# A rotary embedding's half swap moved from DMA to VectorE, with new instruction orders on every queue

## The diff under test

The 32 swapping DMAs and their semaphores go. `rotate_b` reads one half of the partitions of `biased`, multiplies it by the sine table on the same partitions, and writes to the other half of `swapped`, once per half. Since the table's sign then sits on the other half, `rotate_sum` subtracts.

```diff
         @block.sync
-            def swap_halves(V, i):
-                sp.wait_ge(qk_biased, 4 * (V - NG) + i + 1)
-                for half in range(2):
-                    lo, hi = half * (P // 2), (1 - half) * (P // 2)
-                    sp.dma_start(swapped[lo:lo + P // 2, i], biased[hi:hi + P // 2, i]).then_inc(swap_in[i], 16)
...
         @block.vector
             def rotate_b(V, i):
-                dve.wait_ge(swap_in[i], 32 * (V - NG) + 32)
-                half = swapped[:, i].rearrange("p (h t) -> p h t", h=2)
-                dve.tensor_tensor(half, half, rope(1), ALU.mult).then_inc(rot_b_done, 1)
+
+                dve.wait_ge(qk_biased, 4 * (V - NG) + i + 1)
+                for half in range(2):
+                    lo, hi = half * (P // 2), (1 - half) * (P // 2)
+                    last = dve.tensor_tensor(swapped[lo:lo + P // 2, i].rearrange("p (h t) -> p h t", h=2),
+                                             biased[hi:hi + P // 2, i].rearrange("p (h t) -> p h t", h=2),
+                                             rope_sb[hi:hi + P // 2, 1].unsqueeze(1).to_broadcast([P // 2, 2, T]), ALU.mult)
+                last.then_inc(rot_b_done, 1)
...
-                dve.tensor_tensor(qkT_pair(i), qkT_pair(i), swapped[:, i].rearrange("p (h t) -> p h t", h=2), ALU.add).then_inc(rot_done, 1)
+                dve.tensor_tensor(qkT_pair(i), qkT_pair(i), swapped[:, i].rearrange("p (h t) -> p h t", h=2), ALU.subtract).then_inc(rot_done, 1)
```

The steps of all five engines' lists, and the loads, stand in a new order. No step other than the swaps is added, dropped or given to another engine. The first loads:

```diff
         @block.sync
-            load_x(0)
             load_x(1)
             load_pair(0)
+            load_x(0)
             load_pair(1)
             load_pair(2)
+            load_constants()
             load_pair(4)
-            load_constants()
             load_pair(5)
             load_pair(6)
+            load_plain(11)
+            load_pair(8)
+            load_plain(7)
+            load_pair(9)
             load_pair(10)
+            load_pair(12)
             load_plain(3)
-            load_pair(8)
-            load_pair(9)
...
```

The opening of block 2's rotation on VectorE, and the experts on TensorE at the end:

```diff
         @block.vector
+            rotate_b(4, 0)
             rotate_a(4, 0)
             rotate_a(4, 1)
-            rotate_b(4, 0)
             rotate_b(4, 1)
+            rotate_b(4, 2)
+            rotate_a(4, 2)
+            rotate_b(4, 3)
             rotate_sum(4, 0)
             rotate_sum(4, 1)
-            rotate_a(4, 2)
             rotate_a(4, 3)
-            rotate_b(4, 2)
             rotate_sum(4, 2)
-            rotate_b(4, 3)
             rotate_sum(4, 3)
...
         @block.tensor
             expert_in(0)
             expert_in(1)
+            expert_in(2)
+            expert_in(3)
             expert_out(0, 1)
+            transpose_comb()
             expert_out(0, 0)
             expert_out(1, 0)
-            expert_in(2)
-            transpose_comb()
-            expert_in(3)
             expert_out(1, 1)
             bias_terms()
+            expert_out(2, 0)
+            expert_out(3, 0)
             expert_out(2, 1)
             expert_out(3, 1)
-            expert_out(2, 0)
-            expert_out(3, 0)
```

More of the change, by code:

```diff
@@ L280, in stored @@
                 sp.wait_ge(out_stored, 16 * NT)
-            load_x(0)
             load_x(1)
             load_pair(0)
+            load_x(0)
             load_pair(1)
             load_pair(2)
+            load_constants()
             load_pair(4)
-            load_constants()
             load_pair(5)
             load_pair(6)
+            load_plain(11)
+            load_pair(8)
+            load_plain(7)
+            load_pair(9)
             load_pair(10)
+            load_pair(12)
             load_plain(3)
-            load_pair(8)
-            load_pair(9)
+            load_pair(13)
             load_plain(15)
-            load_pair(13)
-            load_pair(12)
-            load_plain(7)
             load_pair(16)
+            load_pair(17)
             load_pair(14)
-            load_pair(17)
+            load_plain(23)
+            load_pair(20)
             load_pair(18)
+            load_pair(22)
             load_pair(21)
             load_plain(19)
-            load_pair(20)
-            load_plain(11)
-            load_pair(22)
             load_pair(25)
+            load_pair(26)
             load_pair(24)
-            load_plain(32)
[L312 to L335, removed]
+            load_plain(31)
+            load_pair(28)
+            load_pair(29)
+            load_plain(27)
+            load_pair(30)
+            load_plain(33)
+            load_plain(32)
+            load_plain(35)
             load_plain(34)
-            load_plain(35)
             store(0)
@@ L405, in _ @@
             rms_power(3, 3)
+            split_low(14)
+            split_low(16)
             split_low(17)
@@ L591, in _ @@
             copy_probsT(0, 3)
+            copy_v(1, 1)
             copy_qkT(1, 0)
             copy_qkT(1, 1)
-            split_high(10)
+            square_sums(2, 0)
             copy_qkT(1, 2)
             copy_qkT(1, 3)
-            square_sums(2, 0)
-            copy_o(0, 1)
             exp_head(1, 0)
             exp_head(1, 1)
+            copy_o(0, 1)
+            split_high(13)
             square_sums(2, 1)
+            exp_head(1, 2)
+            exp_head(1, 3)
             copy_probsT(1, 0)
             copy_probsT(1, 1)
-            exp_head(1, 2)
-            exp_head(1, 3)
             square_sums(2, 2)
@@ L639, in _ @@
             exp_head(3, 0)
+            exp_head(3, 1)
+            copy_v(3, 0)
             copy_o(2, 1)
-            exp_head(3, 1)
             copy_v(3, 1)
@@ L663, in _ @@
             add_bias(5, 0)
+            split_high(24)
             copy_v(4, 0)
@@ L666, in _ @@
             add_bias(5, 1)
-            split_high(24)
-            split_high(25)
             add_bias(5, 2)
             add_bias(5, 3)
+            copy_v(5, 0)
+            split_high(25)
+            copy_v(5, 1)
             exp_head(4, 0)
             exp_head(4, 1)
-            copy_v(5, 0)
             exp_head(4, 2)
-            copy_v(5, 1)
+            split_high(26)
+            add_bias(6, 0)
+            copy_probsT(4, 0)
+            copy_probsT(4, 1)
             exp_head(4, 3)
-            copy_probsT(4, 0)
-            add_bias(6, 0)
+            exp_head(5, 0)
             add_bias(6, 1)
[L680 to L684, removed]
             copy_o(4, 0)
             copy_probsT(4, 2)
+            add_bias(6, 2)
             copy_probsT(4, 3)
+            copy_probsT(5, 0)
             add_bias(6, 3)
+            split_high(28)
+            copy_o(4, 1)
+            exp_head(5, 1)
+            exp_head(5, 2)
+            exp_head(5, 3)
             copy_v(6, 0)
-            copy_o(4, 1)
-            split_high(28)
-            copy_probsT(5, 0)
+            split_high(29)
             copy_probsT(5, 1)
-            split_high(29)
-            exp_head(5, 2)
             copy_v(6, 1)
+            exp_head(6, 0)
+            copy_probsT(5, 2)
+            copy_o(5, 0)
             add_bias(7, 0)
-            exp_head(5, 3)
-            exp_head(6, 0)
+            add_bias(7, 1)
+            copy_probsT(5, 3)
             exp_head(6, 1)
-            copy_o(5, 0)
             split_high(30)
-            copy_probsT(5, 2)
-            copy_probsT(5, 3)
-            add_bias(7, 1)
             add_bias(7, 2)
             copy_o(5, 1)
-            add_bias(7, 3)
-            copy_probsT(6, 0)
             exp_head(6, 2)
             exp_head(6, 3)
+            copy_probsT(6, 0)
+            copy_probsT(6, 1)
+            add_bias(7, 3)
             copy_v(7, 0)
             copy_v(7, 1)
-            copy_probsT(6, 1)
-            exp_head(7, 0)
+            copy_o(6, 0)
             copy_probsT(6, 2)
             copy_probsT(6, 3)
-            copy_o(6, 0)
+            exp_head(7, 0)
             exp_head(7, 1)
             exp_head(7, 2)
-            exp_head(7, 3)
             copy_o(6, 1)
@@ L724, in _ @@
             copy_probsT(7, 1)
+            exp_head(7, 3)
+            copy_o(7, 0)
             copy_probsT(7, 2)
-            copy_o(7, 0)
             copy_probsT(7, 3)
@@ L998, in _ @@
             low_qkT(0, 1)
+            split_high(6)
+            scale_qk(1, 0)
             row_max(0, 0)
-            scale_qk(1, 0)
             row_max(0, 1)
@@ L1011, in _ @@
             row_max(0, 2)
+            row_max(0, 3)
             scale_qk(1, 3)
-            row_max(0, 3)
+            inverse(0, 2)
+            low_v(0, 1)
             low_probsT(0, 0)
             low_probsT(0, 1)
-            inverse(0, 2)
             inverse(0, 3)
@@ L1020, in _ @@
             low_v(1, 0)
-            low_v(1, 1)
+            split_high(9)
             low_probsT(0, 2)
             low_probsT(0, 3)
-            split_high(9)
+            make_mask()
             low_qkT(1, 0)
             low_qkT(1, 1)
+            low_v(1, 1)
+            split_high(12)
+            row_max(1, 0)
+            row_max(1, 1)
             low_qkT(1, 2)
```

(262 more changed lines are left out.)

103 lines of the change are left out of this document (43 added, 60 removed).

## The program it belongs to

```python
# block 1: attention, 16 heads of 128, RMS norm on q and k, no mask
qn, kn = rms_norm(x @ wq, q_scale), rms_norm(x @ wk, k_scale)
out = softmax(qn @ kn.T) @ (x @ wv) @ wo

# block 2: attention with biases, a rotary embedding and a causal mask, then a mixture of 4 experts
q = (h @ wq + bq);  k = (h @ wk + bk)
q = q * cos + rotate_half(q) * sin          # rotate_half: (x1, x2) -> (-x2, x1), halves of the 128
k = k * cos + rotate_half(k) * sin
h = h + softmax(causal(q @ k.T / sqrt(128))) @ v @ wo + bo
out = h + moe(layernorm(h))                 # top 2 of 4, gelu
```

## Baseline

| | |
|---|---|
| time, median of 3 runs (lowest, highest) | 226.16 us (211.83, 235.52) |
| profiled execution, its own time | 211.7 us |
| its span (slowest core; the others from 206.0) | 209.9 us |
| TensorE busy | 192.7 us (92%) |
| VectorE busy | 150.8 us (72%) |
| ScalarE busy | 132.3 us (63%) |
| GpSimd busy | 78.2 us (37%) |
| transfers `swapped<-biased` | 32 of 128 KB, 2.3 us from issue to landing (median) |
| chain that ended last | TensorE 65%, DMA 12%, VectorE 9%, issue 5%, ScalarE 4% |

### Its profile

How to read it: one execution, slowest core, us unless ns; L and a number is a source line. 1 busy time by engine, 2 the same in 40 slices (tenths; PEclk the granted TensorE clock), 3 DMA queues, 4 the chain that set the end, 5 groups by cost and what they waited for, 6 DMA issues and landing times.

```text
span 209.9 us, 3865 instructions; the slowest of 8 cores (206.0 to 209.9 us)
## 1 busy us (share of the span) xinstructions
PE 192.7 (92%) x1188; PEld 171.2 (82%) x1188; DVE 150.8 (72%) x421; ACT 132.3 (63%) x434; POOL 78.2 (37%) x72
## 2 busy tenths in 40 slices
PE   1998998899999999999899969999999999989990
PEld 1876786699998899999799858998998878878870
DVE  1477796879788966964847989796998983154374
ACT  2479876788799976771183956959873776343200
POOL 0226395192697480073463270315360020025002
PEclk9999999999999999999999988999999999999999
DMA  4994485445023742004507666565204802300001
GB/s 93 278 216 170 92 215 199 147 156 200 2 101 103 218 181 103 2 0 142 162 19 162 167 154 205 158 189 153 53 8 92 249 0 103 103 2 3 0 0 50
DMA packets 13389, 24.42 MB, mean 116 GB/s; under 512 B 1204, under 2 KB 1976, under 8 KB 13368
## 3 DMA queue, kind: packets, MB, share of 16 engines
q1 hardware_dynamic: 13224, 24.10, 39.6%
q10 hardware_dynamic: 144, 0.07, 0.1%
HBM read 19.70 MB, written 0.26 MB: 95 GB/s over the span
## 4 chain that ended last, share of the span: by engine, by line
PE 65%; DMA 12%; DVE 9%; issue 5%; ACT 4%; SPq 2%; POOL 1%; DVEq 0%; POOLq 0%
PE ps_proj L1306 11%; DMA w_stage<-in_weights 10%; PE ps_proj L1302 7%; PE ps_proj L1396 6%; PE ps_y L1396 6%; PE ps_tr L1360 5%; PE ps_o L1376 5%; PE ps_s L1343 4%; PE ps_s L1339 3%; PE ps_proj L1419 3%; PE ps_tr L1261 3%; PE ps_tr L1325 3%; PE ps_o L1380 2%; DMA swapped<-biased 2%; DVE probs L908 2%
## 5 line engine op out<-in xcount | busy, mean ns | idle before, releaser
L354 POOL TENSOR_TENSOR w_low<-w_stage,w_high 128x1024 fp32r<-128x1024 f32 x19 | 47.8, 2532 | 52.0 <-ACT w_high L441 47.3
L908 DVE TENSOR_SCALAR probs<-probs,inv_sum 128x256 f32<-128x256 f32 (+1 forms) x64 | 20.4, 367 | 0.4
L361 POOL TENSOR_TENSOR rstd<-var_eps,minus_half 128x1 f32<-128x1 f32 (+1 forms) x10 | 6.2, 621 | 35.4 <-DVE var_eps L765 35.4
L1306 PE MATMUL ps_proj<-w_high,xT_high 128*128 128x512 f32 x52 | 18.5, 437 | 0.2 <-DVE qk_rows L858 0.2
L1396 PE MATMUL ps_y<-w_whole,oT 128*128 128x256 f32 x64 | 17.4, 379 | 0.0
L441 ACT ACTIVATE w_high<-w_stage 128x1024 fp32r<-128x1024 f32 x15 | 15.6, 1066 | 2.6 <-DMA w_stage<-in_weights 2.6
L1360 PE MATMUL ps_tr<-packed,probs 128*128 128x128 f32 x112 | 16.2, 274 | 1.1 <-DVE probs L908 1.1
L1261 PE MATMUL ps_tr<-zeros 128*128 128x128 f32 x90 | 12.8, 300 | 4.6 <-DVE zeros L742 4.6
L1306 PE MATMUL ps_proj<-w_low,xT_high 128*128 128x512 f32 x52 | 16.7, 404 | 0.3 <-DVE w_low L825 0.3
L367 POOL TENSOR_TENSOR rstd_qk<-meansq,minus_half_qk 128x4 f32<-128x4 f32 x16 | 16.2, 1013 | 1.3
L872 DVE TENSOR_TENSOR qk_rows<-biased,packed 128x512 f32<-128x512 f32 x16 | 14.3, 904 | 3.2 <-ACT biased L479 2.6
(11 more groups left out here) (185 smaller groups left out, 524.8 us busy)
## 6 DMA issues: line engine op xcount, KB each, us to landing
w_stage<-in_weights SPq DMA_DIRECT2D x24, 512.0 KB, 6.6
w_whole<-in_weights SPq DMA_DIRECT2D x12, 512.0 KB, 4.9
swapped<-biased SPq DMA_DIRECT2D x32, 128.0 KB, 2.3
packed<-in_pack SPq DMA_DIRECT2D x1, 357.0 KB, 11.2
x<-in_x SPq DMA_DIRECT2D x2, 128.0 KB, 3.4
out<-final SPq DMA_DIRECT2D x2, 128.0 KB, 1.8
bo_sb<-in_bo SPq DMA_DIRECT2D x1, 128.0 KB, 11.7
packed<-in_pack ACTq DMA_DIRECT2D x1, 64.0 KB, 3.4
```

The source lines that it names most:

```text
L354: pool.tensor_tensor(w_part[1][:, slot(p)], w_stage[:, stage(p)], w_part[0][:, slot(p)].bitcast(F32), ALU.subtract).then_inc(w_split, 1)
L908: last = dve.tensor_scalar(probs[:, hd, t, 0:n], probs[:, hd, t, 0:n], inv_sum[:, hd, t:t + 1], None, ALU.mult)
L1306: last = pe.matmul(proj_bank(V, i)[:], xT_part[a][:, c, (i % 2) * P:(i % 2 + 1) * P], w_cols(4 * V + m, c * GW, GW, w), start=(n == 0), st ...
```

## Forecast, written ahead of the run

In the second attention layer TensorE was almost full, VectorE close behind; added products would overfill VectorE, mostly hidden. From 211.8 us, plus 1 for that layer, minus 1.3, gives 211.5 us, range 206 to 218.

## Timing with the edit

New time over old: 1.0325, so slower.

The change made the kernel slower: the ratio to the kernel before is 1.0325, with a 95% interval of 1.0182 to 1.0469, 218.6 and 219.7 us against 211.8 and 212.7. In the other runs, of both kernels alike, the cores of one die ran at a lower clock, so the medians over all runs (222.47 after, 219.42 before) say little, and those runs are left out of every time and ratio here, of the experiments too.

What follows compares the result with a forecast made beforehand.

Steps and rivals of the forecast that it cites:

- most of that is hidden: End of second attention layer: of VectorE's 8 us slide, only plus 1 us remains, 185 against 184.
- largely output projection that no longer has to wait its turn: TensorE's 11.75 us after 172 us in the second layer; only 5 us must follow the last normalisation.
- The slide: Second attention layer: VectorE's last normalisation moves by some 8 us, from 172 to 180.
- the 4.9 us of gaps that were to stay: VectorE, second attention layer: gaps with nothing to wait for, added to 66.5 us of work, making about 71.
- the orders would return 1 to 2 us outside block 2: New orders of loads, and of the experts at the end, may return 1 to 2 us.
- The transfers were to return at most 2.3 us: Second layer's opening: 32 removed transfers cost the chain 3.82 us once; TensorE's 2.3 us idle caps the return.

## Afterwards

### Why the prediction was wrong

The forecast was 211.5 us, within 2% likeliest. The kernel took 218.6 and 219.7.

**The main cause was named, and then discounted.** The rotation's sine product became two vector instructions, and VectorE had no room for them in the second block. With one product in place of the two, all else as after the change, the kernel took 206.6 us (one run) instead of 218.9 and 219.9: the added products cost 12.8 us, more than the whole loss of some 7. They also ate the gain: dropping the 32 transfers alone, in the orders of before, was worth 3.5 us (207.7 to 208.6 us, ratio 0.983, 0.973 to 0.994).

**The step that failed is "most of that is hidden".** The prediction let VectorE's last normalisation of the second block slide by 8 us, from 172 to 180, and then hid 7 of them: of the 12 us that TensorE still had to do behind it, "largely output projection that no longer has to wait its turn", only 5 were to remain. The last normalisation, before and after (start us, us):

```profile
175.18 0.55 DVE L908 TENSOR_SCALAR probs<-probs,inv_sum 128x128 f32<-128x128 f32 x2
```

```profile
184.55 0.55 DVE L890 TENSOR_SCALAR probs<-probs,inv_sum 128x128 f32<-128x128 f32 x2
```

It slid from 175.73 to 185.10 us, by 9.4, and the tail behind it, up to the end of the block at 183.87 and 192.07 us, shrank from 8.1 to 7.0 us, by 1.2. So 1.2 us were hidden and not 7. Even these go with the new orders: with one product in them the tail is 6.8 us too, and with two products in the old ones 8.1. The tail had also been misread: 172 us was the edge of a stretch, not the last normalisation, so 8.1 us stood behind it and not 12. TensorE works through a fixed list, and in that list scores stand ahead of projections; when scores waited for VectorE, the work that could have filled the gap waited behind them. In block 2 TensorE's idle time went from 3.5 us (85.3 less 81.8 busy) to 9.6 (93.9 less 84.3), 6.1 of the 8.7 us lost. The other 2.5 are longer busy time, and go with the clock: the granted clock fell to a mean of 0.83 from 126 to 136 us and 0.66 from 177 to 182, each time around a wait for VectorE of 2.4 to 2.5 us. Eight score matmuls right behind such a wait took 2.90 us, where the kernel before did eight in 1.31.

**The slide came out near, 8 us for 9.4, partly by luck.** The added work was counted at one listed duration per rotation, 16 x 0.68 = 10.9 us, but VectorE's busy time in the second block rose by 13.6 us, from 66.3 to 79.9. Against that, the 4.9 us of gaps that were to stay shrank to 2.5. The two errors nearly cancel. Of the 13.6 us the products make 11.4: by so much the busy time differs (57.6 and 69.0 us) between the two kernels when GpSimd's subtractions in this block are cut short. In a row of vector instructions the products cost more than their listed time shows: plain ones of 128 partitions follow each other every 0.60 us although each is listed at 0.68, and the products across the halves every 0.70. The Trainium skill, page "VectorE: DVE Perf Modes", section "Two Vector instructions with no wait between them", gives a rule that fits: an instruction whose inputs or output start in another group of 32 partitions than the last ones is held until every earlier vector instruction has finished. By that rule each product here would be held, and the trace agrees, with 0.70 us against 0.60.

**A cost that no step named: GpSimd.** Eight subtractions of about 2.5 us on GpSimd fall into block 2, and a vector instruction that starts beside one and works on SBUF alone can last until it ends, 2.8 us instead of 0.69. That was so before the change too, so the prediction's busy time had most of it unseen: cut to a sixteenth, these subtractions gave VectorE back 8.7 us in block 2 before the change (66.3 to 57.6) and 10.9 after it (79.9 to 69.0), and the change added the 2.2 us between them. But before it VectorE had gaps and TensorE was the limit. With the cut the kernel before took only 3 us less (ratio 0.986), while the kernel after took 209.0 and 210.9 us with all its products, some 9 us less: after the change it is VectorE's time that sets block 2. The shortened instructions lie in part on the rotations' own path, so this run alone does not tell the engine's total from that path; that VectorE had only 2.5 us of gaps in the 69.5 us in which it did the rotations speaks for the total. The Trainium skill, page "GPSIMD Engine Reference", section "Specifications", states that GpSimd shares its memory interfaces with VectorE and contends with vector instructions that have two inputs there; the products, the cosine products and the sums are such instructions, and the trace agrees, with up to 2.77, 2.85 and 2.88 us for them in place of 0.69.

**What was right.** That VectorE would be full (67.0 of 69.5 us) and its work stretch past the old end; that the transfers were on the path once, where block 2 opens; and that the orders would return 1 to 2 us outside block 2: what follows it took 24.8 to 25.0 us on the eight cores instead of 26.0 to 26.5, and it did so in the new orders with one product as well. Which of the reordered steps did that was not tested, and a gain in block 1 is not shown.

**What was right in part.** The transfers were to return at most 2.3 us, TensorE's idle time at the opening, and the sum counted none of it. With the transfers dropped alone, TensorE's idle time in block 2 did fall by 2.3 us (3.5 to 1.2), but its busy time fell by another 2.1 (81.8 to 79.7), with a granted clock of 1.00 in place of 0.98; these are the slowest cores of the two runs. Inside block 2 the new orders were worth far more than forecast with the two products, 99.5 us in the old orders and 93.9 in the new, and nothing with one, 80.9 and 81.3.

**What stays open:** how the 12.8 us divide between the products and their meetings with GpSimd. In the new orders VectorE's busy time in block 2 is 59.6 us with one product and 79.9 with two. That is 20.3 us more, of which the products make some 11.4; the rest would be meetings, which these orders then mostly avoided with one product; that is argued, not shown. No run had one product and short subtractions.

### What to carry to other kernels

Work moved from a DMA queue to an engine is paid by that engine's room in the stage where it lands: here VectorE had 55.6 us of work in 63, and 13.6 us more made it the limit, whatever the share of busy time over the whole span (72%) said. An engine with a fixed list does not fill a stall with later work, so let a delay count in full unless the list has independent steps ahead of the one that waits. Count a vector instruction by the distance of start times to its neighbours, and look at what the other engines do while single instances of it last four times as long.

### What the runs showed of the hardware

- A vector `tensor_tensor` on SBUF, 0.69 us alone, lasted up to 2.88 us while GpSimd ran one of 128x1024 (2.4 us or more). Normalisations, with one tensor input in SBUF, were held too: from 153.87 us two took 1.56 us together beside a subtraction from 152.70 to 155.08, where two others took 0.55. With GpSimd's cut to 128x64 the longest of 32 products took 0.690 us. Vector instructions that read the scores from PSUM went on beside a subtraction: from 119.4 to 120.6 us they kept their 0.28 and 0.42 us while GpSimd worked from 119.06 to 121.77.
- Vector instructions of 64 partitions cost as much as those of 128 (0.686 against 0.684 us), and in a row, alternating between the halves, they start 0.70 us apart, where those of 128 start 0.60 apart. No run tells the smaller width from the alternating.
- Behind a wait of 2.4 us, TensorE's granted clock was 0.66 in the mean from 177 to 182 us: of the two levels, 1.2 and 2.4 GHz, it ran mostly at the lower. In block 2 the busy time grew by 2.5 us beside 6.1 us more of idle time, so the time lost to the waits was more than the waits.
